# Second attention: gathers in four runs of two a batch, counts in place of GpSimd's drains, positions copied once

## The chip, the core and the metric

The kernel runs on one core of a Trainium2 chip. The metric is the device time of one execution in microseconds, as the median of several runs. TensorE (PE) does the matrix products, VectorE (DVE) and ScalarE (ACT) the elementwise work, GpSimd (POOL) slower elementwise work and the indirect DMAs, SyncE (SP) most of the other DMAs. Each engine runs its own list of instructions in order; semaphores, which are counts that an engine raises and another waits for, are all that orders the engines among each other.

## The reference

Two layers, each an attention and a feed-forward part, with a layer norm behind every part, on 16 sequences of 256 tokens of 128 features:

```python
x = norm(x + attn0(x))     # two-layer input net, 16 heads of 64, banded mask
x = norm(x + moe(x))       # 16 experts, each token goes to its best 4
x = norm(x + attn1(x))     # low-rank corrected projections, 16 heads of 8
x = norm(x + recur(x))     # a state is carried over the 16 sequences

# moe: hidden = gelu(x @ w1[e] + b1[e]); y[e] = hidden @ w2[e] + b2[e]
#      out = sum over the 4 best experts of weight * y
# recur, for each sequence t:
#      f, i = sigmoid(x@wf + c@uf + bf), sigmoid(x@wi + c@ui + bi)
#      c = f * c + i * tanh(x@wc + c@uc + bc)
#   h = tanh(x@wo + c_final@uo + bo)
```

(In `recur` the reference walks over the first axis of a tensor of 16 by 256 by 128: a "batch" below is one of these 16, and the state c is 256 tokens by 128 features.)

## The kernel before

There are three stages. The first attention takes the first 620 us or so. The mixture of experts runs as 144 tiles of 128 rows, each tile for one expert, until about 980 us; its result rows lie in the DRAM tensor `xs`, in the order of the experts. The second attention, with the recurrence, runs from about 980 to 1415 us, and the last norm closes the kernel.

The second attention is written out engine by engine as iterations b = -1 to 17, each of eight **steps** p = 0 to 7, and each step handles two of the 16 heads. Its batches are staggered: in iteration b the scores of batch b + 1 and the exponentials and values of batch b are computed, batch b + 2 is projected, batch b + 3 leaves the second norm (x2), batch b - 1 leaves the third (x3), and batch b - 2 goes through the gates of the recurrence. In a step TensorE computes the transposed scores (L935), ScalarE exponentiates them (L1183), TensorE multiplies with the values (L947, even steps), ScalarE copies the product (`oTc`, L1187), TensorE transposes it back (L967) and VectorE divides. Beside that TensorE computes the plain scores of the next batch (L1018), of which VectorE takes the row maxima (L1512, counted in `max_done`, 16 a batch). The gates are computed in steps 4 and 6 (L1034 to L1038); ScalarE's tanh of the last one (L1208) raises `gate_act`.

GpSimd runs `outputs(b, par)` (L652) once an iteration. In its order:

- `deviations` (L607): waits for VectorE's variances (step 4) and takes a power, L612.
- `fetch(b, par, 0)` (L585): four indirect DMAs, the **gathers** (L598), each of which brings 128 rows from `xs` into the buffer `yk` (three slots); eight of them bring the four expert rows of the 256 tokens of batch b + 5. The row numbers stand in `pos_all`; ahead of each four gathers they are copied into the buffer `posc` (L595), which has two halves of four, and GpSimd waits for that copy by the count `posc_ready`. The first call also copies the weights `gcur`.
- `keep` (L614): waits for x3 and x2 (step 6) and copies them into `x_all` (L618, L622).
- `combine` (L625): waits until ScalarE has weighed batch b + 4's rows in steps 5 and 6 (`weigh`, L1229) and adds them up in three additions (L630, L632, L634) with a drain between them. A drain holds GpSimd until all its earlier work is done.
- `new_state` (L636): waits for `gate_act` and forms the new state c2 in five instructions (L640 to L646) with two drains; then it adds the bias to the recurrence's output (L650).
- `fetch(b, par, 1)`: the other four gathers. They close the iteration on GpSimd and so run while the other engines are in the next one, at its step 4 or so.

Gathers run for b up to 10, since batch 15 is the last. `weigh` of iteration b + 1 reads what `fetch` of iteration b brought. `need_alone` is a wait with an instruction of its own. During the expert tiles `fetch_paced` (L601) issues single gathers of the first three batches of `yk`, a tile or two apart.

Of the kernel before, what the change touches and what calls it, by code (L numbers as in the profile page):

```python
# [112 lines left out]
def build(nc, t, out):  # L113
    ctx = ExitStack()
    with ctx:
        def sb(name, shape, dt=fp32, c=ctx):
            return c.enter_context(nc.sbuf_tensor(name, shape, dt))
# [122 lines left out]
        lora_b = sb("lora_b", [RANK, 4, D], c=e1)  # L240
        e1.close()
        yk = sb("yk", [128, 3, TT * TOPK, D])
        posc = sb("posc", [128, 2, TT * TOPK // 2], u32)
        gcur = sb("gcur", [128, 3, TT * TOPK])
        sums = sb("sums", [128, 2 * TT, D])
        acc, res2 = sums[:, 0:TT, :], sums[:, TT:2 * TT, :]
# [44 lines left out]
        def rows_of(b):  # L291
# [16 lines left out]
            yk_in0 yk_in1 gates_in weighed comb_done var2_ready pow2_ready posc_ready xo_kept h_full fin_dve var3_ready pow3_ready scale_ready h_act fin_ready out_done""".split()  # L308
        s = {n: sem(n) for n in names}


# [24 lines left out]
        def has(b, off):  # L336
            return 0 <= b + off < B if isinstance(b, int) else True
# [161 lines left out]
        def _(pool):  # L499
# [82 lines left out]
                for k in range(2):  # L582
                    pool.wait_ge(s[f"ys_out{k}"], 8 * n)

            def fetch(b, par, half, begin=0, end=TT * TOPK // 2):  # L585

                if has(b, 5):
                    slot, count = (par + 2) % 3, TT * TOPK // 2
                    if begin == 0:
                        need_alone(pool, f"yk_in{half}", 16 * count * (b + 5))  # L590
                        if half == 0:
                            need_alone(pool, "comb_done", b + 3)
                            g.tensor_copy(gcur[:, slot, :], gate_all[:, bass.ds(b + 5, 1), :].rearrange("q o k -> q (o k)")).then_inc(s["gates_in"], 1)
                        first = bass.ds((b + 5) * TT * TOPK + count * half, count)
                        g.tensor_copy(posc[:, half, :], pos_all[:, first]).then_inc(s["posc_ready"], 1)  # L595
                        need_alone(pool, "posc_ready", 2 * (b + 5) + (half + 1))
                    for n in range(begin, end):
                        g.indirect_dma_start(out=yk[:, slot, count * half + n, :], out_offset=None, in_=xs,  # L598
                                             in_offset=bass.IndirectOffsetOnAxis(posc[:, half, n:n + 1], 0)).then_inc(s[f"yk_in{half}"], 16)

            def fetch_paced(b, half, n, tiles):  # L601

                for k in range(TT * TOPK // 2):
                    at_tile(n + k * tiles)
                    fetch(b, b % 3, half, k, k + 1)

            def deviations(b):  # L607

# [16 lines left out]
            def combine(b, par):  # L625

                if has(b, 4):
                    need_alone(pool, "weighed", 2 * (b + 5))
                    y4 = yk[:, (par + 1) % 3, :, :].rearrange("q (i k) d -> q i k d", i=TT)
                    g.tensor_tensor(y4[:, :, 0:2, :], y4[:, :, 0:2, :], y4[:, :, 2:4, :], ALU.add)  # L630
                    g.drain()
                    g.tensor_tensor(acc, y4[:, :, 0, :], y4[:, :, 1, :], ALU.add)  # L632
                    g.drain()
                    g.tensor_tensor(acc, acc, x_all[:, bass.ds((b + 4) * TT, TT), :], ALU.add).then_inc(s["comb_done"], 1)  # L634

            def new_state(b):  # L636

                if has(b, -2) and not (isinstance(b, int) and b >= B):
                    need_alone(pool, "gate_act", b - 1)
                    g.tensor_scalar(tf[:, :], tf[:, :], 1.0, 0.5, ALU.add, ALU.mult)  # L640
                    g.tensor_scalar(ti[:, :], ti[:, :], 1.0, None, ALU.add)
                    g.drain()
                    g.tensor_tensor(c2[:, :], c2[:, :], tf[:, :], ALU.mult)
                    g.tensor_tensor(tg[:, :], tg[:, :], ti[:, :], ALU.mult)
                    g.drain()
                    g.tensor_tensor(c2[:, :], c2[:, :], tg[:, :], ALU.add).then_inc(s["scan_done"], 1)  # L646
                if has(b, -2):
                    need_alone(pool, f"free{GB[0]}", tally[GB[0]].before(b, GB[1] + 1))
                    xo = xo_all[:, bass.ds((b - 2) * TT, TT), :]
                    g.tensor_tensor(xo, xo, bo2[:, :].rearrange("q (o d) -> q o d", o=1).to_broadcast([128, TT, D]), ALU.add).then_inc(s["xo_kept"], 1)  # L650

            def outputs(b, par):  # L652
                deviations(b)
                fetch(b, par, 0)
                keep(b)
                combine(b, par)
                new_state(b)
                fetch(b, par, 1)

            def combine_ahead(b, n):  # L660

# [1048 lines left out]
```

## Time and profile before

| | us |
|---|---|
| median of 3 runs | 1426.08 |
| lowest and highest run | 1421.41, 1426.82 |
| the profiled execution (its span) | 1445.1 |
| TensorE busy in it | 1272.4 (88%) |
| VectorE busy | 1014.5 (70%) |
| ScalarE busy | 931.4 (64%) |
| GpSimd busy | 770.7 (53%) |

The profile is that of one execution, and its time is known by its span alone, from the first to the last instruction; all times of rows count from the start of that span. A row of a timeline gives the start, the duration, the engine, the line of the kernel, the operation, what is written from what, how many instructions were merged, and in brackets how long the engine had been idle before and what it had waited for. The releaser "remote" (in the chain of waits: "another core or an unknown queue") means that the profile has no event of this core that explains the end of the wait. The starts of matrix products are recorded, their ends are modelled.

### The profile page before, as it was taken

What the parts mean: (1) busy time and instruction counts of PE and PEld (TensorE: products, weight loads), DVE (VectorE), ACT (ScalarE), POOL (GpSimd) and SP (SyncE); (2) the same over time, 40 slices, a digit from 0 to 9 for tenths busy, and PEclk for the clock granted to TensorE, in tenths of its full rate; (3) what the DMA queues carried; (4) which work ended last, traced back from release to release, by engine and by line L of the source; (5) the groups of instructions that cost most, each with busy time, mean ns of one, the idle gap of its engine ahead of it and who ended that gap; (6) DMA issues with size and microseconds to landing.
All of it is one profiled execution on the core that took longest, in us unless ns stands there. A gap on an engine that the chain in (4) does not pass through costs nothing.

```text
span 1445.1 us, 36685 instructions
## 1 busy us (share of the span) xinstructions
PE 1272.4 (88%) x9756; PEld 971.6 (67%) x9756; DVE 1014.5 (70%) x3763; ACT 931.4 (64%) x2825; POOL 770.7 (53%) x981
## 2 busy tenths in 40 slices
PE   7999999999999999984899998996787788788973
PEld 3777776777777777764899998993455455455652
DVE  2677777777777777775677776766787677678835
ACT  5878777777777778772465665653565555556644
POOL 1557777777777777775222121235466666664132
PEclk9999999999999999997899999997899989999997
DMA  9612222221112222221222223222323223222102
GB/s 340 206 60 74 73 73 73 73 73 54 47 51 72 69 71 71 73 74 58 62 71 82 77 82 90 81 79 65 80 58 78 67 53 85 58 61 64 36 1 59
DMA packets 149016, 110.98 MB, mean 77 GB/s; under 512 B 12833, under 2 KB 137249, under 8 KB 148770
## 3 DMA queue, kind: packets, MB, share of 16 engines
q1 hardware_dynamic: 139842, 92.45, 22.0%
q0 software_dynamic: 8192, 16.79, 4.1%
q8 instruction: 46, 0.75, 0.2%
q14 instruction: 72, 0.59, 0.1%
q10 hardware_dynamic: 864, 0.39, 0.1%
HBM read 47.27 MB, written 61.93 MB: 76 GB/s over the span
## 4 chain that ended last, share of the span: by engine, by line
PE 60%; DVE 10%; issue 8%; ACT 7%; another core or an unknown queue 4%; DMA 3%; SPq 3%; DVEq 3%; ACTq 1%; POOL 0%; POOLq 0%
PE psum L911 9%; PE psum L922 8%; PE psum L798 6%; PE psum L835 6%; PE psum L853 5%; PE psum L746 4%; PE psum L815 3%; PE psum L753 3%; PE psum L947 3%; PE psum L747 3%; ACT wall L1183 2%; PE psum L935 2%; PE psum L1018 2%; ACT P L1153 2%
## 5 line engine op out<-in xcount | busy, mean ns | idle before, releaser
L554 POOL TENSOR_SCALAR P<-P,rinv 128x192 f32<-128x192 f32 (+1 forms) x384 | 308.5, 816 | 158.7 <-DVE rinv L1335 151.7
L1153 ACT ACTIVATE P<-shifted,least 128x192 f32<-128x192 f32 (+1 forms) x512 | 240.2, 470 | 100.6 <-DVE least L1321 99.1
L1175 ACT ACTIVATE hid<-psum,wA 128x128 f32<-128x128 f32 x576 | 164.4, 368 | 123.8 <-PE psum L911 120.2
L1512 DVE TENSOR_REDUCE mx<-psum 128x2 f32<-128x512 f32 x256 | 165.2, 687 | 66.4 <-PE psum L1018 42.3
L1321 DVE CUSTOM_DVE_ANT_0 shifted<-psum,band 128x192 f32<-128x192 f32 (+1 forms) x512 | 168.9, 385 | 27.5 <-PE psum L798 27.2
L598 POOL DMA_INDIRECT yk<-xs,posc x128 | 125.6, 981 | 107.4 <-DVE wA L1473 57.6
L1183 ACT ACTIVATE wall<-psum 128x1024 f32<-128x1024 f32 x128 | 130.8, 1022 | 65.7 <-PE psum L935 47.5
L911 PE MATMUL psum<-xgT,wA 128*128 128x128 f32 x1152 | 156.0, 279 | 2.0 <-ACT hid L1175 1.4
L922 PE MATMUL psum<-wB,hid 128*128 128x128 f32 x1152 | 152.6, 276 | 0.0
L911 PEld LDWEIGHTS psum<-xgT,wA 128*128 128x128 f32 x1152 | 143.3, 195 | 3.2 <-ACT hid L1175 1.8
L835 PEld LDWEIGHTS psum<-ident,P 128*128 128x128 f32 x1024 | 117.6, 141 | 35.8 <-issue 29.4
L544 POOL DMA_INDIRECT xs<-x1c,pos x120 | 120.3, 1002 | 39.1 <-issue 35.1
L922 PEld LDWEIGHTS psum<-wB,hid 128*128 128x128 f32 x1152 | 140.6, 193 | 0.0
L835 PE MATMUL psum<-ident,P 128*128 128x128 f32 x1024 | 134.9, 275 | 3.6 <-POOL P L554 1.5
L798 PE MATMUL psum<-kT,qT 64*128 64x192 f32 (+1 forms) x1024 | 131.5, 375 | 0.6 <-DVE least L1321 0.6
L853 PE MATMUL psum<-PT,V 128*64 128x256 f32 (+1 forms) x1024 | 111.0, 359 | 0.7 <-DVE PT L1309 0.7
L798 PEld LDWEIGHTS psum<-kT,qT 64*128 64x128 f32 x1024 | 80.2, 186 | 38.6 <-issue 36.9
L1153 ACT ACTIVATION_READ_ACCUMULATOR P<-shifted,least 128x1 f32 x512 | 95.9, 187 | 0.0
L1473 DVE COPY wA<-wall 128x516 f32 x144 | 63.0, 437 | 41.5 <-ACT hid L1175 28.0
L1309 DVE COPY PT<-psum 128x448 f32<-128x448 f32 x128 | 79.1, 618 | 16.9 <-PE psum L853 7.3
L746 PE MATMUL psum<-hT,wg 128*128 (+1 forms) x256 | 88.9, 429 | 1.4 <-ACT kT L1110 0.9
L1476 DVE COPY wB<-wall 128x640 f32 x144 | 74.2, 515 | 20.9 <-DVE yrow L1502 1.5
(261 smaller groups left out, 2537.0 us busy)
## 6 DMA issues: line engine op xcount, KB each, us to landing
xs<-zrow SPq DMA_DIRECT2D x34, 1024.0 KB
xg<-xs SPq DMA_DIRECT2D x144, 64.0 KB, 1.8
xs<-yrow SPq DMA_DIRECT2D x144, 64.0 KB
wall<-in_wall SPq DMA_DIRECT2D x1, 8232.0 KB, 36.3
qkd<-parts SPq DMA_DIRECT2D x64, 96.0 KB
kst<-qkd SPq DMA_DIRECT2D x22, 128.0 KB
qst<-qkd SPq DMA_DIRECT2D x22, 128.0 KB
wall<-qkd SPq DMA_DIRECT2D x20, 128.0 KB
```

The lines of the kernel that those rows point to most:

```text
L554: g.tensor_scalar(x, x, rinv[:, par, n:n + 1], None, ALU.mult).then_inc(s["pn_ready"], 1)
L746: mm(J[:, 0:N], wg[:, r * 128:(r + 1) * 128], tok, start=True, stop=True)
L798: last = mm(bk[:, c0:c0 + w], qT[64 * h:64 * h + 64, p, it * 128:(it + 1) * 128], kT[64 * h:64 * h + 64, p, 0:w], start=True, stop=True)
L835: last = nc.tensor.transpose(bk[:, c0:c0 + 128], P[:, par1, it, h, jt * 128:(jt + 1) * 128], ident[:, :])
L853: last = mm(OTB[64 * h:64 * h + 64, k * N + c0:k * N + N], V[:, jt, r * 128 + 64 * h:r * 128 + 64 * h + 64], PT[:, k, h, keys], start=(jt ...
L911: mm(up(n, f), wA[:, n % 4, f * 128:(f + 1) * 128], xgT[:, n % 4, :], start=True, stop=True).then_inc(s["up_mm"], 1)
L922: last = mm(DN[n % 2][:, 0:D], hid[:, m, f, :], wB[:, m, f * D:(f + 1) * D], start=(f == 0), stop=(f == FC - 1))
L1153: last = sc.activation(P[:, par, it, h, 0:w], shifted[:, par, it, h, 0:w], ACT.Exp, scale=-1.0, bias=least[:, par, n:n + 1], accum_out=row ...
L1175: sc.activation(hid[:, n % 4, f, :], up(n, f), ACT.Gelu, bias=wA[:, n % 4, F + f:F + f + 1]).then_inc(s["hid_ready"], 1)
L1183: sc.activation(pc[:, p % 4, :, :, :].rearrange("q h j n -> q (h j n)"), ST, ACT.Exp, scale=SCALE1).then_inc(s["exps1"], 1)
L1321: v.tensor_tensor_reduce(out=shifted[:, par, it, h, 0:w], in0=bk[:, c0:c0 + w], in1=band[:, it, 0:w], scale=-SCALE0, scalar=3.0e38, op0=AL ...
L1512: v.tensor_reduce(out=mx[:, :, h], in_=SB[(par + 1 + h) % 3].rearrange("q (i n) -> q i n", i=TT), axis=mybir.AxisListType.X, op=ALU.max).t ...
```

## The change

On GpSimd's second attention alone:

- `fetch` takes a range of the eight gathers, and `outputs` calls it four times with two gathers: behind the deviations, behind the new state, behind the combine, and at the end.
- The last two wait for `max_done` at H1 * (b + 2) + 6, the row maxima of step 2 in the next iteration.
- The order is deviations, two gathers, keep, new state, two gathers, combine, two gathers, the bias of the recurrence's output (now `keep_outputs`), wait, two gathers. Before, it was deviations, four gathers, keep, combine, new state with that bias, four gathers.
- `rows_wanted` copies all eight row numbers and the weights at once at the beginning of an iteration; `posc` has three slots of eight.
- In `combine` and `new_state` each drain is replaced: the instruction ahead of it raises a count (`sum_part`, `gated_part`), and GpSimd waits for it.

```diff
-        posc = sb("posc", [128, 2, TT * TOPK // 2], u32)
+        posc = sb("posc", [128, 3, TT * TOPK], u32)
...
+            def rows_wanted(b, par):
+                if has(b, 5):
+                    slot = (par + 2) % 3
+                    need_alone(pool, "comb_done", b + 3)
+                    g.tensor_copy(gcur[:, slot, :], gate_all[:, bass.ds(b + 5, 1), :]...).then_inc(s["gates_in"], 1)
+                    g.tensor_copy(posc[:, slot, :], pos_all[:, bass.ds((b + 5) * TT * TOPK, TT * TOPK)]).then_inc(s["posc_ready"], 1)
+
+            def fetch(b, par, begin, end):
                 if has(b, 5):
                     slot, count = (par + 2) % 3, TT * TOPK // 2
...
+                    need_alone(pool, "posc_ready", b + 6)
                     for n in range(begin, end):
-                        g.indirect_dma_start(out=yk[:, slot, count * half + n, :], out_offset=None, in_=xs,
-                                             in_offset=bass.IndirectOffsetOnAxis(posc[:, half, n:n + 1], 0)).then_inc(s[f"yk_in{half}"], 16)
+                        if n % count == 0:
+                            need_alone(pool, f"yk_in{n // count}", 16 * count * (b + 5))
+                        g.indirect_dma_start(out=yk[:, slot, n, :], out_offset=None, in_=xs,
+                                             in_offset=bass.IndirectOffsetOnAxis(posc[:, slot, n:n + 1], 0)).then_inc(s[f"yk_in{n // count}"], 16)
...
-                    g.tensor_tensor(y4[:, :, 0:2, :], y4[:, :, 0:2, :], y4[:, :, 2:4, :], ALU.add)
-                    g.drain()
-                    g.tensor_tensor(acc, y4[:, :, 0, :], y4[:, :, 1, :], ALU.add)
-                    g.drain()
+                    g.tensor_tensor(y4[:, :, 0:2, :], y4[:, :, 0:2, :], y4[:, :, 2:4, :], ALU.add).then_inc(s["sum_part"], 1)
+                    need_alone(pool, "sum_part", 2 * (b + 1) + 1)
+                    g.tensor_tensor(acc, y4[:, :, 0, :], y4[:, :, 1, :], ALU.add).then_inc(s["sum_part"], 1)
+                    need_alone(pool, "sum_part", 2 * (b + 1) + 2)
...
             def outputs(b, par):
+                rows_wanted(b, par)
                 deviations(b)
-                fetch(b, par, 0)
+                fetch(b, par, 0, 2)
                 keep(b)
+                new_state(b)
+                fetch(b, par, 2, 4)
                 combine(b, par)
-                new_state(b)
-                fetch(b, par, 1)
+                fetch(b, par, 4, 6)
+                keep_outputs(b)
+                if has(b, 5):
+                    need_alone(pool, "max_done", H1 * (b + 2) + 6)
+                fetch(b, par, 6, 8)
```

## Rows read from the trace of the kernel before

**Rows 1.** The waits, 1040 to 1300 us: total, times, longest.
```profile
ACT oTc L1187 <- remote: 29.6, 11, 4.3
DVE mx L1512 <- remote: 14.7, 8, 3.5
```

**Rows 2.** ScalarE in order of time, batches with gathers.
```profile
1080.43 0.38 ACT L1190 ACTIVATE oT<-psum 128x256 f32<-128x256 f32 x1
...
1208.41 1.02 ACT L1183 ACTIVATE wall<-psum 128x1024 f32<-128x1024 f32 x1 [0.24 <-PE psum L935]
1212.64 0.60 ACT L1201 ACTIVATE parts<-psum 128x512 bf16<-128x512 f32 x1 [1.05 <-PE psum L975]
1215.84 0.44 ACT L1194 ACTIVATE v<-psum 128x128 f32<-128x128 f32 x2
1217.25 1.02 ACT L1183 ACTIVATE wall<-psum 128x1024 f32<-128x1024 f32 x1 [0.96 <-PE psum L935]
1222.59 0.38 ACT L1187 ACTIVATE oTc<-psum 128x256 f32<-128x256 f32 x1 [4.32 <-remote]
1223.58 1.03 ACT L1183 ACTIVATE wall<-psum 128x1024 f32<-128x1024 f32 x1
1227.05 1.00 ACT L1183 ACTIVATE wall<-psum 128x1024 f32<-128x1024 f32 x1
1230.69 0.38 ACT L1187 ACTIVATE oTc<-psum 128x256 f32<-128x256 f32 x1 [2.63 <-remote]
1232.75 1.02 ACT L1183 ACTIVATE wall<-psum 128x1024 f32<-128x1024 f32 x1
...
1295.96 0.41 ACT L1190 ACTIVATE oT<-psum 128x256 f32<-128x256 f32 x1
```

**Rows 3.** TensorE in order of time: the product that step 4's oTc copies.
```profile
1217.57 1.07 PE L947 MATMUL psum<-wall,v 128*32 128x256 f32 x16 [0.36 <-DVEq L1596]
```

**Rows 4.** GpSimd in order of time, the same batch.
```profile
1206.89 1.26 POOL L630 TENSOR_TENSOR yk<-yk 128x512 f32<-128x512 f32 x1 [2.36 <-ACT yk L1229]
1208.97 0.73 POOL L632 TENSOR_TENSOR sums<-yk 128x256 f32<-128x256 f32 x1 [0.81 <-issue]
1210.63 0.40 POOL L640 TENSOR_SCALAR tf<-tf 128x256 f32<-128x256 f32 x1
1213.57 0.73 POOL L646 TENSOR_TENSOR c<-c,tg 128x256 f32<-128x256 f32 x1
1216.59 1.06 POOL L598 DMA_INDIRECT yk<-xs,posc  x1 [0.82 <-POOL posc L595]
1220.45 0.94 POOL L598 DMA_INDIRECT yk<-xs,posc  x1 [0.30 <-issue]
1222.48 1.04 POOL L612 TENSOR_TENSOR rstd<-ve,minus_half 128x4 f32<-128x4 f32 x1 [1.08 <-DVE ve L94]
1224.65 1.03 POOL L598 DMA_INDIRECT yk<-xs,posc  x1 [0.83 <-POOL posc L595]
```

**Rows 5.** ScalarE in order of time, a stretch in which no gather runs.
```profile
1307.27 1.00 ACT L1183 ACTIVATE wall<-psum 128x1024 f32<-128x1024 f32 x1
1310.80 1.01 ACT L1183 ACTIVATE wall<-psum 128x1024 f32<-128x1024 f32 x1
1312.63 1.02 ACT L1183 ACTIVATE wall<-psum 128x1024 f32<-128x1024 f32 x1 [0.27 <-PE psum L935]
1321.34 1.02 ACT L1183 ACTIVATE wall<-psum 128x1024 f32<-128x1024 f32 x1 [0.76 <-PE psum L935]
1325.57 1.02 ACT L1183 ACTIVATE wall<-psum 128x1024 f32<-128x1024 f32 x1
```

**Rows 6.** VectorE in order of time: maxima of step 2, x3 of step 6.
```profile
1215.64 1.28 DVE L1512 TENSOR_REDUCE mx<-psum 128x2 f32<-128x512 f32 x2
1227.21 0.60 DVE L1563 TENSOR_SCALAR x3c<-sums,mv,rstd 128x128 f32<-128x128 f32 x2
```

**Rows 7.** The head of the profile's page.
```profile
span 1445.1 us, 36685 instructions
```

More of the change, by code:

```diff
@@ L307, in build @@
             qkd_out stk zeros_out nm_ready x2_ready x2_kept x3_ready x3_kept gate_act scan_done
-            yk_in0 yk_in1 gates_in weighed comb_done var2_ready pow2_ready posc_ready xo_kept h_full fin_dve var3_ready pow3_ready scale_ready h_act fin_ready out_done""".split()
+            yk_in0 yk_in1 gates_in weighed sum_part comb_done gated_part var2_ready pow2_ready posc_ready xo_kept h_full fin_dve var3_ready pow3_ready scale_ready h_act fin_ready out_done""".split()
         s = {n: sem(n) for n in names}
@@ L583, in stored @@
                     pool.wait_ge(s[f"ys_out{k}"], 8 * n)
-            def fetch(b, par, half, begin=0, end=TT * TOPK // 2):
+            def rows_wanted(b, par):
+                if has(b, 5):
+                    slot = (par + 2) % 3
+                    need_alone(pool, "comb_done", b + 3)
+                    g.tensor_copy(gcur[:, slot, :], gate_all[:, bass.ds(b + 5, 1), :].rearrange("q o k -> q (o k)")).then_inc(s["gates_in"], 1)
+                    g.tensor_copy(posc[:, slot, :], pos_all[:, bass.ds((b + 5) * TT * TOPK, TT * TOPK)]).then_inc(s["posc_ready"], 1)
+            def fetch(b, par, begin, end):
                 if has(b, 5):
                     slot, count = (par + 2) % 3, TT * TOPK // 2
[L589 to L596, printed above, removed]
+                    need_alone(pool, "posc_ready", b + 6)
                     for n in range(begin, end):
-                        g.indirect_dma_start(out=yk[:, slot, count * half + n, :], out_offset=None, in_=xs,
-                                             in_offset=bass.IndirectOffsetOnAxis(posc[:, half, n:n + 1], 0)).then_inc(s[f"yk_in{half}"], 16)
+                        if n % count == 0:
+                            need_alone(pool, f"yk_in{n // count}", 16 * count * (b + 5))
+                        g.indirect_dma_start(out=yk[:, slot, n, :], out_offset=None, in_=xs,
+                                             in_offset=bass.IndirectOffsetOnAxis(posc[:, slot, n:n + 1], 0)).then_inc(s[f"yk_in{n // count}"], 16)
             def fetch_paced(b, half, n, tiles):
@@ L604, in fetch_paced @@
                     at_tile(n + k * tiles)
-                    fetch(b, b % 3, half, k, k + 1)
+                    if half == 0 and k == 0:
+                        rows_wanted(b, b % 3)
+                    first = TT * TOPK // 2 * half + k
+                    fetch(b, b % 3, first, first + 1)
             def deviations(b):
@@ L639, in new_state, with keep_outputs @@
                     need_alone(pool, "gate_act", b - 1)
[L640 to L645, printed above, removed]
+                    g.tensor_scalar(tf[:, :], tf[:, :], 1.0, 0.5, ALU.add, ALU.mult).then_inc(s["gated_part"], 1)
+                    g.tensor_scalar(ti[:, :], ti[:, :], 1.0, None, ALU.add).then_inc(s["gated_part"], 1)
+                    need_alone(pool, "gated_part", 4 * (b - 2) + 2)
+                    g.tensor_tensor(c2[:, :], c2[:, :], tf[:, :], ALU.mult).then_inc(s["gated_part"], 1)
+                    g.tensor_tensor(tg[:, :], tg[:, :], ti[:, :], ALU.mult).then_inc(s["gated_part"], 1)
+                    need_alone(pool, "gated_part", 4 * (b - 2) + 4)
                     g.tensor_tensor(c2[:, :], c2[:, :], tg[:, :], ALU.add).then_inc(s["scan_done"], 1)
+            def keep_outputs(b):
                 if has(b, -2):
```

## The prediction

> **What bounds the kernel now.** I read the waits of the second attention first, then ScalarE's order of time in a batch that gathers and in one that doesn't, then GpSimd's in the same batch, and last who released what.
>
> Over 1040 to 1300 us the longest wait of ScalarE, 29.6 us ahead of the copy oTc in 11 places, and one of VectorE's longest, 14.7 us ahead of the row maxima in 8, have no releaser that the profile can name [rows 1]. Both wait for TensorE. In order of time [rows 2] the exponentials of a batch's eight steps (two heads each, called step 0 to 7) run unheld from step 0 at 1208.41 to step 4 at 1217.25. Then oTc of step 4 comes at 1222.59, 4.32 us idle before it, although the product that it copies stood at 1217.57 and took 1.07 us [rows 3]. The same happens in step 6 (oTc at 1230.69, idle 2.63).
>
> GpSimd's rows name the cause [rows 4]. Its four gathers run from 1216.59 to 1220.45 (start of the last), and the next four from 1224.65 on; oTc of step 4 is released 2.14 us after the start of the fourth. What TensorE signalled in the first 0.65 us of a run still gets through: step 4's exponential begins at 1217.25, 0.66 after the first gather. What it signals later is held until 2.15 us after the last gather's start. So I read a **hold**: while a run of gathers lasts, TensorE's counts don't reach the others. With gathers 1.29 us apart ((1220.45 - 1216.59) / 3), a run of four holds from 0.65 to 6.0 us after its start, 5.4 us, and a run of two would hold 1.29 + 2.15 - 0.65 = 2.8 us.
>
> The price in time: step by step, the gathering batch takes 8.84 (step 0 to 4), 6.33 (4 to 5), 3.47 (5 to 6), 5.70 (6 to 7) and about 2.2 to the next step 0, 26.6 us; from 1080.43 to 1295.96 eight batches take 26.94 each [rows 2]. Without a run the same stretches take 8.71, 4.23, 3.47 (taken from the gathering batch, where nothing is held there), 3.53 and 1.83: 21.8 us [rows 5]. Holds cost 2.1 in step 4 and 2.2 in step 6, the rest is 0.5: **some 4.8 of 26.6 us a batch**.
>
> **The change, part by part.** The eight gathers of a batch stay eight, each of about 0.95 us on GpSimd. Four runs of two hold 4 x 2.8 = 11.2 us a batch, against 2 x 5.4 = 10.8 before. What counts is not the sum but what of each hold meets an engine with other work. I call the runs (i) behind the deviations, (ii) behind the new state, (iii) behind the combine, (iv) behind the count of row maxima of the next batch's step 2, and count from step 4's exponential as 0.
>
> *Run (iv)* replaces the first run of four. The maxima of step 2 end at 1216.92 [rows 6], so it can start where the old one did (1216.59), unless GpSimd comes later; its hold ends 2.6 us sooner, at about 2.7 instead of 5.34. Step 5's exponential then comes at 3.3 to 4.45, against 6.33 now and 4.23 unheld. The wait for the maxima stands last in GpSimd's batch; behind it are only the next copies and deviations, whose input comes at 5.2 (1222.48 - 1217.25), so nobody waits for it. The gathers of (iv) are weighed only in step 6, some 6 us after they land.
>
> *Run (i)* replaces the second. The deviations' power takes 1.04, now starts 5.23 behind step 4 and won't be later. The two copies and the wait for the position copy (1222.48 + 1.04 to 1224.65, 1.1 us) move ahead, so its gathers start at 5.5 to 6.5, hold from 6.2 to 9.9 at most. Step 6's exponential (at 6.8 to 7.9) has its input before. oTc behind it is held up to 1.0, but what follows it waits for TensorE's next gates anyway: 0.1 to 0.6.
>
> *Run (ii)* is new in its place. The last x3 now ends at 10.56 (1227.21 + 0.60 - 1217.25) and up to 1.4 sooner when the holds are short; GpSimd copies x3 and x2 (1.1), makes the new state, 3.67 (1210.63 to 1213.57 + 0.73), and gathers from 14.3 to 14.9 on, some 1.5 to 2 us into the next batch's step 0 (3.3 + 3.47 + 4.13 + 1.83 = 12.7 to 12.85). The hold lies at 15.0 to 18.3 over step 1, whose parts would come at 12.85 + 4.23 = 17.1 (1212.64 - 1208.41) and come at 18.3, or at 19.1 where the row of maxima ahead of them is held too: **1.2 to 2.0**, passed on, since VectorE's subtraction and maxima follow from it.
>
> *Run (iii)* follows the combine, 3.74 (1206.89 to 1210.63), at 20.5 to 21.3, and holds to 23.9 or 24.7 over step 3. The v copy (7.43 behind step 0, with 1.6 of run (ii): 21.9) comes 2.0 to 2.8 late; step 4's exponential now waits 0.96 beyond it, which covers that much: **1.0 to 1.8** [rows 2].
>
> Together a batch takes 8.71 + 1.6 + 1.0 to step 4, 3.3 to step 5 (what (iii) delayed, (iv) needn't again), 3.47, 3.53 + 0.6, and 1.83: 24.1; with the late ends of (ii) and (iii) and of (iv), 25.7. I take **24.9**.
>
> *Counts for drains.* Four drains go, four waits on an own count come. A wait on an own count costs 0.82 to 0.83 ahead of each run now (the brackets at 1216.59 and 1224.65) [rows 4]; drained neighbours are 0.81 apart after the sum of yk (1206.89 + 1.26 to 1208.97) while the new state's five instructions with both drains take 3.67, so those are short. So a count costs between -0.7 and +0.8, GpSimd at most 3 us a batch. It hides while GpSimd waits for VectorE (in this walk 2.7 us from the end of (iv) to the deviations, 1.5 from the end of (i) to x3); beyond that it moves (ii) and (iii) back, whose bounds stand above. I take 0. *Positions once*: one copy of 0.18 and one wait of 0.82 fewer, inside (i). *New state sooner, combine later*: the state is wanted in step 4, the sum acc too; acc now stands 2.2 us behind step 0 (1210.63 - 1208.41) and would stand 7.6 behind it (20.4 - 12.8), against a reader behind step 4, at 8.7 or later. Nobody waits; if that gap of 1 to 4 us were gone, VectorE's norms would come late by what lacks.
>
> The page "SBUF — State Buffer" of the Trainium skill (SBUF: two separate sides) says the engines' ports and the DMAs' are disjoint and neither slows the other. By it the unnamed waits would not come from gathers; the second rival is that. The release 2.14 us behind the run speaks against it.
>
> **Sum.** Eight batches from 1080 to 1296 gain 26.9 - 24.9 = 2.0 each, 16.0 us. The first gathering batches have no new state and two cheaper holds; with four they may lose what the last one gains: 0. The span of the profiled execution is 1445.1 [rows 7], 1.3% above the median of 1426.08; 16.0 x 0.987 = 15.8, so 1426.1 - 15.8 = **1410 us**.
>
> **Rivals.**
> 1. *Short holds vanish.* If a run of two shortens each idle wait by 2 x 1.29 = 2.6 and (ii) and (iii) meet work enough, step 4 keeps 1.7 of idle and step 6 none; a batch falls by 4 to 4.5: 8 x 4.2 = 34 and something from the other gathering batches, 1426 - 38 = 1388. For it: 2.63 in step 6 is just gone. Against it: steps 0 to 3 have waits below 1 us only, so nothing there hides 2.8. Chance 0.15.
> 2. *No effect.* The holds follow the eight gathers and not their grouping (11.2 against 10.8), and what (i) and (iv) give back, (ii) and (iii) take: 1426, give or take 7. That is also what comes out if the waits have another cause, or if GpSimd, by then with little idle time, runs (iii) and (iv) together as one run of four, so that the change doesn't do what it says. Chance 0.22.
> 3. *Slower.* Steps 0 to 3 are a tight exchange between TensorE, ScalarE and VectorE, unheld today. If (ii) and (iii) cost their whole 2.8 each there, the batch stands at 21.8 + 5.6 + 0.6 + 0.6 = 28.6, 1.7 more than 26.9; times 8, and half of that in the early batches: 1426 + 17 = 1443. It decides from the point where (ii) and (iii) together cost over 4.0 us a batch. Against it: step 4's 0.96 cover and the overlap of (iii) with (iv). Chance 0.16.
>
> **How the numbers follow.** Forecast (1397 to 1419) 0.47, the rivals 0.15, 0.22 and 0.16. Faster by over 0.5% (below 1419; half a per cent is about what a measurement of this kernel can tell from no change): 0.47 + 0.15 = 0.62; within: 0.22; slower: 0.16. The range takes the bounds of the batch, 24.1 to 25.7 (1404 to 1417), half of the first rival's side (1390) and most of the third's (1436); some 2 in 10 stay outside.
>
> **What would show it.** Steps 4 to 5 near 3.5 and 6 to 7 near 4; unnamed waits ahead of oTc well under 29.6 us, and new ones in steps 1 and 3, ahead of parts and v; releases still about 2.1 us behind the last gather, now of two. The period of step 0 to step 0 shows the sum. Wrong would be: runs that merge, holds that stay 5 us, or a GpSimd that is late for the deviations.

## The result, and the profile after

The kernel after takes 1416.81 us (median of 9 runs, 1415.26 to 1422.59), the kernel before 1426.78 in the same comparison: a ratio of 0.9943, with a 95% interval of 0.9922 to 0.9964 (reckoned from all runs, so it isn't the ratio of the two medians). A second comparison, on another occasion, gave 1421.93 us and 0.9965 (0.9945 to 0.9984). The change gains between a third and six tenths of a per cent, 5 to 10 us. 1410 was forecast: the direction was right, the 16 us were too many.

| | before, profile of the prediction | before, 2nd and 3rd profile | after, 1st and 2nd profile |
|---|---|---|---|
| span, us | 1445.1 | 1423.5, 1425.2 | 1420.8, 1419.5 |
| a batch that gathers (mean of 8) | 26.94 | 24.56, 24.54 | 23.72, 23.49 |
| waits with no named releaser, 1040 to 1300 us | 44.3 ahead of oTc and the maxima | none | none |

The execution of before that the prediction read is longer than all of the timed ones shown here (the highest is 1434.71). The step that failed is visible in the middle column already, so the profile after is read beside a second profile of before.

First the waits of the second attention, kernel after, 1040 to 1300 us (engine, line, releaser: us in total, times, longest). They answer [rows 1].

```profile
ACT wall L1198 <- PE psum L950: 40.9, 46, 3.4
POOL rstd L618 <- DVE ve L94: 28.8, 11, 8.9
...
PE psum L1033 <- DMA qst<-qkd: 12.1, 8, 2.2
```

The same view of the kernel before, second profile:

```profile
ACT wall L1183 <- PE psum L935: 45.5, 47, 3.5
...
POOL sums L632 <- issue: 20.2, 11, 2.5
...
PE psum L1018 <- DMA qst<-qkd: 15.5, 8, 2.9
```

No wait "remote" stands in either. What stands there instead is a wait that the prediction's trace hardly had (0.4 us, once, from 1040 to 1270 us): TensorE waits for the DMA that brings the stack of q and k, qst, back from HBM.

ScalarE in a batch of the kernel after answers [rows 2]: exponentials (wall), and the copy that makes parts, from which q and k go out.

```profile
1194.70 0.60 ACT L1216 ACTIVATE parts<-psum 128x512 bf16<-128x512 f32 x1 [1.05 <-PE psum L990]
...
1196.36 0.41 ACT L1205 ACTIVATE oT<-psum 128x256 f32<-128x256 f32 x1
1196.98 1.02 ACT L1198 ACTIVATE wall<-psum 128x1024 f32<-128x1024 f32 x1 [0.22 <-PE psum L950]
...
1199.21 1.02 ACT L1198 ACTIVATE wall<-psum 128x1024 f32<-128x1024 f32 x1 [0.86 <-PE psum L950]
...
1203.44 1.02 ACT L1198 ACTIVATE wall<-psum 128x1024 f32<-128x1024 f32 x1
...
1206.93 1.00 ACT L1198 ACTIVATE wall<-psum 128x1024 f32<-128x1024 f32 x1
...
1210.54 1.01 ACT L1198 ACTIVATE wall<-psum 128x1024 f32<-128x1024 f32 x1
...
1212.34 1.03 ACT L1198 ACTIVATE wall<-psum 128x1024 f32<-128x1024 f32 x1 [0.24 <-PE psum L950]
...
1215.49 1.02 ACT L1198 ACTIVATE wall<-psum 128x1024 f32<-128x1024 f32 x1 [1.83 <-PE psum L950]
...
1217.83 0.60 ACT L1216 ACTIVATE parts<-psum 128x512 bf16<-128x512 f32 x1 [1.05 <-PE psum L990]
```

Steps 4 to 5 take 4.23, 5 to 6 3.49, 6 to 7 3.61: all unheld, as in [rows 5]. The wait is between steps 0 and 1 (1212.34 to 1215.49). SyncE's and TensorE's rows of the same batch tell why: the parts are written out (qkd), the loads of the stack begin once these writes have landed, and the next scores (L1033) wait for the last load.

```profile
1197.93 2.60 SPq L439 DMA_DIRECT2D qkd<-parts  x4
1202.47 0.25 SPq L446 DMA_DIRECT2D qst<-zeros  x1
...
1206.72 0.48 SPq L456 DMA_DIRECT2D qst<-qkd  x1
...
1214.41 0.61 PE L1033 MATMUL psum<-kst,qst 128*128 128x256 bf16 x4 [1.20 <-DMA qst<-qkd]
1214.86 0.60 PE L950 MATMUL psum<-qst,kst 128*128 128x256 bf16 x4
...
1216.35 0.59 PE L990 MATMUL psum<-x2T,cwqk 128*128 128x256 f32 x2
```

TensorE works in order, so behind those scores stand the scores of step 1 (L950) and the product (L990) of which the next parts are copied. That closes a **loop**: from the end of one copy of the parts (1195.30) 19.1 us to the scores, 4.0 more to the end of the next copy (1218.43). A period of the second attention is the round trip of q and k by way of HBM and about 4.2 us behind it.

GpSimd, the same stretch, answers [rows 4]:

```profile
1193.43 1.27 POOL L636 TENSOR_TENSOR yk<-yk 128x512 f32<-128x512 f32 x1
1194.88 0.76 POOL L638 TENSOR_TENSOR sums<-yk 128x256 f32<-128x256 f32 x1 [0.18 <-POOL yk L636]
...
1196.78 0.97 POOL L601 DMA_INDIRECT yk<-xs,posc  x1 [0.15 <-issue]
1198.05 0.96 POOL L601 DMA_INDIRECT yk<-xs,posc  x1 [0.30 <-issue]
1199.03 0.73 POOL L659 TENSOR_TENSOR wall<-wall,bo 128x256 f32 x1
1199.92 0.96 POOL L601 DMA_INDIRECT yk<-xs,posc  x1 [0.16 <-issue]
```

Runs (iii) and (iv) are practically one run of four, with one addition between them; the wait for the maxima is mostly met when GpSimd comes to it. A wait on a count costs 0.18 where a drain cost up to 2.5 us (the row of before above: 20.2 in 11 places).

### The profile page after: what moved, and what is told of

Read it like the earlier page. It is cut to its first block, busy times and chain, and to the rows that moved or that the text cites. A ratio compares the mean times of both kernels' runs of the same rounds, so it can differ in the third digit from the quotient of the medians.

```text
span 1420.8 us, 36750 instructions
## 1 busy us (share of the span) xinstructions
PE 1262.2 (89%) x9756; PEld 972.4 (68%) x9756; DVE 1019.9 (72%) x3763; ACT 930.6 (65%) x2825; POOL 772.0 (54%) x965
## 3 DMA queue, kind: packets, MB, share of 16 engines
q1 hardware_dynamic: 139842, 92.45, 22.6%
## 4 chain that ended last, share of the span: by engine, by line
PE 25%; DMA 11%; SPq 7%; DVE 5%; issue 2%; DVEq 1%; ACT 1%; ACTq 0%
PE psum L926 9%; PE psum L937 8%; DMA qst<-qkd 5%; DMA wall<-qkd 3%; SPq L454 3%; DMA qkd<-parts 2%; SPq L439 2%; SPq L456 1%; PE psum L1033 1%; PE psum L914 1%; PE psum L950 1%; DVE mx L1527 1%; DVE parts L1594 1%; PE psum L989 1%; DVE rest L1588 1%
## 5 line engine op out<-in xcount | busy, mean ns | idle before, releaser
L868 PEld LDWEIGHTS psum<-PT,V 128*64 128x64 f32 x1024 | 68.7, 138 | 30.8 <-issue 8.9
```

What stands on the lines that cost most here:

```text
L868: last = mm(OTB[64 * h:64 * h + 64, k * N + c0:k * N + N], V[:, jt, r * 128 + 64 * h:r * 128 + 64 * h + 64], PT[:, k, h, keys], start=(jt ...
```

## The experiments

One table for all. "Landing" is the time from the end of ScalarE's copy of the parts to the last landing of that batch's stack, from the landings that the trace records; "period" the distance of the oT copies; both are means over the eight batches from the third oT to the eleventh. A dash: not evaluated.

| kernel | median, us | ratio to before (95%) | landing | period |
|---|---|---|---|---|
| before, 2nd profile | 1426.06 | 0.9984 (0.9965 to 1.0004) | 20.25 | 24.56 |
| before, 3rd profile | one run, 1427.03 | - | 20.13 | 24.54 |
| after, 1st profile | 1416.81 | 0.9943 (0.9922 to 0.9964) | 19.48 | 23.72 |
| after, 2nd profile | 1421.93 | 0.9965 (0.9945 to 0.9984) | 19.21 | 23.49 |
| two runs of four, counts and order kept | 1423.02 | 0.9971 (0.9952 to 0.9991) | 19.51, 19.59 | 23.78, 23.85 |
| four runs, old order | 1426.56 | 0.9985 (0.9964 to 1.0007) | 20.06 | 24.23 |
| four runs alone (drains, old order) | 1419.29 | 0.9944 (0.9924 to 0.9964) | 19.58 | 23.72 |
| after with drains | 1424.49 | 0.9981 (0.9966 to 0.9996) | 20.04 | 24.42 |
| after without the wait for the maxima | 1418.56 | 0.9952 (0.9930 to 0.9975) | 19.47 | 23.67 |
| eight in one run | 1415.17 | 0.9930 (0.9907 to 0.9953) | 19.12 | 23.72 |
| two and six | 1418.60 | 0.9947 (0.9928 to 0.9966) | 19.28 | 23.48 |
| no gathers | 1408.17 | 0.9853 (0.9823 to 0.9883) | 18.42 | 22.82 |
| loads late | 1462.93 | 1.0242 (1.0211 to 1.0272) | 21.83 | 26.97 |
| loads early | 1415.67 | 0.9914 (0.9889 to 0.9939) | 18.68 | 23.27 |
| eight in one run, loads early | 1415.66 | 0.9928 (0.9904 to 0.9951) | 18.53 | 24.38 |
| two and six, loads early | 1411.22 | 0.9893 (0.9868 to 0.9918) | 18.22 | 23.37 |

**Was the profiled execution typical?** The kernel before, twice more, without an edit.

> The kernel before, unchanged, with a new profile. Theory A (the profiled execution was not typical): its unnamed waits of 44.3 us (29.6 ahead of oTc, 14.7 ahead of the row maxima) were larger than in most executions; a new execution near the median of 1426.8 shows a period of the second attention near 25 us where gathers run, not 26.9, and less than half of the unnamed waits. Theory B (the holds are typical): the new profile shows a period of 26.5 to 27 again and some 44 us of unnamed waits, and the gain that the trace promised was lost elsewhere, outside the second attention. Time 1426.8 by both.

> The kernel before once more, for a third profile. If the unnamed waits of 44 us belong to that one execution: none or few of them, a period near 24.5, a span near 1424. If they come and go with the profile: some again, with a span above 1430.

Both new profiles lie at the median, show none of the unnamed waits and a period of 24.5. Theory A holds. The granted clock says the same: in each row the stretch, the busy times and the granted share of full speed (PEclk, third from the end). The execution that the prediction read:

```profile
1080.00:1260.00 180.00, 142.35 (x1162) 94.27 (x1158) 128.32 (x387) 102.25 (x217) 115.94 (x154) 0.92 0.29 69
```

The second profile of before:

```profile
1080.00:1260.00 180.00, 146.37 (x1283) 101.29 (x1284) 144.89 (x431) 114.15 (x240) 129.43 (x170) 0.99 0.32 76
```

In the first one TensorE did less in the same time, at a granted clock of 0.92 in place of 0.99: part of the time between two steps there was run at the lower of the two levels (1.2 in place of 2.4 GHz), behind the idle time of the holds.

**Do runs of gathers hold TensorE's counts at all?** All eight of a batch in one run at the end of GpSimd's batch.

```diff
-                fetch(b, par, 0, 2)
                 keep(b)
                 new_state(b)
-                fetch(b, par, 2, 4)
                 combine(b, par)
-                fetch(b, par, 4, 6)
                 keep_outputs(b)
-                if has(b, 5):
-                    need_alone(pool, "max_done", H1 * (b + 2) + 6)
-                fetch(b, par, 6, 8)
+                fetch(b, par, 0, 8)
```

> The kernel after with all eight gathers of a batch in one run at the end of GpSimd's batch. Theory H (a run of gathers holds TensorE's counts from 0.65 us behind its first start to 2.15 us behind its last): one hold of 7 x 1.29 + 2.15 - 0.65 = 10.5 us a batch, a period of 26 us or more, unnamed waits of ScalarE of 5 us and longer; 1440 or more. Theory R (round trip): no hold; the stack lands at 20 to 20.5 us behind the parts because eight gathers lie beside its transfers, a period of 24.2 to 24.7, 1420 to 1428, and no unnamed waits.

The hold would have cost 10.5 us a batch. GpSimd's first and last gather of one run, then ScalarE in the same stretch:

```profile
1187.33 1.09 POOL L601 DMA_INDIRECT yk<-xs,posc  x1 [0.16 <-issue]
...
1196.38 0.94 POOL L601 DMA_INDIRECT yk<-xs,posc  x1 [0.30 <-issue]
```

```profile
1189.93 1.02 ACT L1193 ACTIVATE wall<-psum 128x1024 f32<-128x1024 f32 x1 [0.22 <-PE psum L945]
...
1191.91 1.02 ACT L1193 ACTIVATE wall<-psum 128x1024 f32<-128x1024 f32 x1 [0.62 <-PE psum L945]
1193.24 0.38 ACT L1197 ACTIVATE oTc<-psum 128x256 f32<-128x256 f32 x1 [0.30 <-PE psum L957]
1195.14 0.47 ACT L1214 ACTIVATE tf<-psum,gcol 128x256 f32<-128x256 f32 x1 [1.52 <-PE psum L1045]
...
1196.01 1.03 ACT L1193 ACTIVATE wall<-psum 128x1024 f32<-128x1024 f32 x1
```

While eight gathers are being issued, step 4's oTc waits 0.30 us and the gate behind it 1.52, both for a named releaser (in the kernel after that gate waits up to 1.5 us as well). The hold as a property of a run of gathers has fallen; the kernel is about as fast as after, not 23 us slower. Theory R was also too dear here: the stack landed at 19.1 and not at 20 or later.

**Is the round trip the bound?** Three kernels: the gathers gone, the loads later, the loads sooner. In the first, `fetch` and ScalarE's wait for its rows run only for the batches fetched ahead.

```diff
-                if has(b, 5):
+                if has(b, 5) and isinstance(b, int) and b < -1:
...
-                need(act, f"yk_in{half}", 16 * count * (b + 5))
+                if isinstance(b, int) and b < 0:
+                    need(act, f"yk_in{half}", 16 * count * (b + 5))
```

> The kernel after without the 96 gathers of the second attention's loop (12 batches; the rows that already lie there are weighed instead). Theory R (round trip): the period is the time from the copied parts of q and k until their stack has landed again by way of HBM (19.5 us in the kernel after, 20.25 in the kernel before) plus 4.2 us; without gathers it lands as in the last batches that gather nothing, at 18.2 to 18.5, the period falls from 23.7 to 22.4-22.7, some 1.2 us in 12 batches: 1401 to 1406. Theory H (holds, as predicted): a batch falls to the unheld 21.8, 1.9 us in 12 batches: 1391 to 1397. If gathers cost nothing by now: 1415 to 1419.

The landing fell to 18.4 as said, the period to 22.82 (22.2 to 22.8 in six of the batches), the time to 1408, a little short of the forecast.

```diff
                     sp.dma_start(qst[load][MROW:MROW + NPART, :, :].rearrange("q (e h) n -> q e (h n)", e=2), no_maxima).then_inc(s["stk"], 16)
+                    need_alone(sp, "stk", 16 * NSTK * (b + 2) + 16)
```

> The kernel after, with one wait more on the way of the stack: SyncE waits until the zeros of the row maxima have landed before it issues the loads of q and k. By theory R every microsecond of it stands in the period: the loads start some 1.5 to 2 us later, the stack lands at 21 to 21.5 us behind the parts, the period is 25.2 to 25.7, and over some 14 batches the time is 1436 to 1447. If the round trip had room (another chain sets the period): 1415 to 1421.

The landing came 2.4 us later, the period 3.3, the time 41 to 46 us (20 to 30 had been expected): every microsecond of delay stands in the period, and more. TensorE's wait in this kernel (1040 to 1270 us), and the granted clock of its batches:

```profile
PE psum L1034 <- DMA qst<-qkd: 21.1, 6, 3.9
```

```profile
1080.00:1260.00 180.00, 145.51 (x1152) 99.30 (x1153) 124.89 (x376) 102.46 (x207) 112.73 (x145) 0.89 0.28 64
```

At a mean of 0.89 in place of 0.99 more of the time runs at the lower level, and the steps behind a long wait are slower:

```profile
1216.88 1.03 PE L1034 MATMUL psum<-kst,qst 128*128 128x256 bf16 x4 [3.34 <-DMA qst<-qkd]
```

These scores took 0.61 us in the kernel after. From them to the end of the next copy (1222.23) pass 5.35 us in place of 4.0, and that is the rest. In the third, k's parts are written first and counted apart:

```diff
-                for w in range(2):
+                for w in (1, 0):
                     for e in range(2):
-                        sp.dma_start(qkd[w, e].rearrange("a r n -> r a n"), parts[64 * e:64 * e + 64, :, w * N:(w + 1) * N]).then_inc(s["qkd_out"], 16)
+                        sp.dma_start(qkd[w, e].rearrange("a r n -> r a n"), parts[64 * e:64 * e + 64, :, w * N:(w + 1) * N]).then_inc(s["kkd_out" if w else "qkd_out"], 16)
...
-                if pair == 0:
-                    need_alone(sp, "qkd_out", 64 * (b + 3))
+                if w == 1 and pair == 0:
                     need_alone(sp, "st_full", 8 * b)
+                    need_alone(sp, "kkd_out", 32 * (b + 3))
+                if w == 0 and pair == 0:
+                    need_alone(sp, "qkd_out", 32 * (b + 3))
```

All loads of k then go ahead of all of q, and the zeros ahead of q's last.

> The kernel after, with k's parts written out before q's and counted apart, so that the loads of k's rows of the stack start when k's writes have landed, and q's rows follow. Theory R (the round trip by way of HBM sets the period): the loads start at 5.8 instead of 7.2 us behind the parts, the stack lands 1.2 to 1.4 us sooner, period 22.4, over some 14 batches 1398 to 1402. If the DMA engines and not the issue set the landing: 0 to 0.5 us sooner, 1410 to 1417. If the round trip is not what sets the period (holds, TensorE or ScalarE): 1415 to 1419 in spite of a sooner landing.

The landing came 0.5 to 0.8 us sooner instead of 1.2 to 1.4, and of that the period kept 0.2 to 0.45: the steps behind the landing took 4.60 in place of 4.24. So the forecast of 1398 to 1402 was missed by far. The round trip is the bound by a narrow margin; other chains are less than a microsecond behind it. The run of eight says the same: its stack landed 0.1 to 0.4 us sooner than that of after, and its period of 23.72 was no shorter.

**Which part of the change pays?** Each part undone alone, and the split alone. In order: two runs of four again; the new state behind the combine again; drains in place of the counts; no wait for the maxima; and before with only the split, its wait for the maxima and the single position copy (after with the second and third edit together).

```diff
-                fetch(b, par, 0, 2)
+                fetch(b, par, 0, 4)
                 keep(b)
                 new_state(b)
-                fetch(b, par, 2, 4)
                 combine(b, par)
-                fetch(b, par, 4, 6)
                 keep_outputs(b)
-                if has(b, 5):
-                    need_alone(pool, "max_done", H1 * (b + 2) + 6)
-                fetch(b, par, 6, 8)
+                fetch(b, par, 4, 8)
```

> The kernel after, with the gathers in two runs of four again (behind the deviations and at the end of the batch, no wait for the maxima); counts, order and the single position copy stay. Theory A with the split as the cause of the gain: 1424 to 1428, the whole gain of 10 us gone, and unnamed waits ahead of oTc come back. Rival (the counts and the order bring the gain, the split nothing): 1415 to 1419.

> The kernel with two runs of four gathers, counts and the new order, for a second profile. Theory R: if this execution lies at the upper level (1422 to 1428), its stack lands later than in the first profile (19.5), at 20 or more; at the lower level 19.5 again. No unnamed waits in either case. If the two runs of four did hold TensorE's counts, the upper level would show them.

Two profiles, at 1418.3 and 1423.3 us, and neither has an unnamed wait; the landing is 19.5 and 19.6, so the guess that the longer execution lands later was wrong. The two differ ahead of the second attention: the first oT stands at 1029.1 in one and 1033.5 in the other. In the second attention the split is worth 0.1 to 0.4 us a batch. In time 1423.0 lies between the two medians of after and before; it doesn't tell the split's part better than that.

```diff
                 keep(b)
-                new_state(b)
                 fetch(b, par, 2, 4)
                 combine(b, par)
                 fetch(b, par, 4, 6)
+                new_state(b)
                 keep_outputs(b)
```

> The kernel after, with four runs of two, but the new state behind the combine as before. If the order of GpSimd's work brings the gain (the new state stands sooner for the steps that read it): 1421 or more. If order does not matter, as the prediction took it: 1415 to 1419.

```diff
-                    g.tensor_scalar(ti[:, :], ti[:, :], 1.0, None, ALU.add).then_inc(s["gated_part"], 1)
-                    need_alone(pool, "gated_part", 4 * (b - 2) + 2)
+                    g.tensor_scalar(ti[:, :], ti[:, :], 1.0, None, ALU.add)
+                    g.drain()
```

(the other three drains likewise)

> The kernel after with GpSimd's four drains of a batch in place of the counts. As the prediction took it, what they cost hides in GpSimd's waits and nothing on the path changes: 1415 to 1419. If a GpSimd that is sooner carries part of the gain: 1420 to 1424. By theory R only what the four runs then meet of the stack's transfers could move it: within 3 us of 1417.

With the order or the counts undone nothing measurable of the gain (old order) or a fifth of a per cent (drains) is left, and both stacks land at 20.0 again. The prediction had both at nothing. The loss is likely and not certain: both intervals overlap that of after's second comparison (0.9945 to 0.9984), and each kernel has one profile, of an execution at the slow end of its own (1429.38 and 1427.79 us). GpSimd's waits in the kernel with drains, 1040 to 1300 us, and in after:

```profile
POOL c L649 <- issue: 14.3, 10, 2.1
POOL sums L638 <- issue: 5.6, 10, 1.5
```

```profile
POOL sums L638 <- POOL yk L636: 2.0, 11, 0.2
POOL c L649 <- POOL ti L647: 1.8, 10, 0.2
```

With the smaller rows of each kernel that is some 14 us more in ten batches, and it moves the gathers: in a middle batch the last six of after start at 1.5, 2.8, 4.6, 5.9, 10.4 and 11.7 us behind the parts, with drains at 3.2, 4.5, 6.3, 7.6, 10.8 and 12.2. The batches differ (the next one with drains has 1.2, 2.5, 4.8, 6.0, 10.7 and 12.0), so the runs don't show that these places are what costs.

```diff
                 keep_outputs(b)
-                if has(b, 5):
-                    need_alone(pool, "max_done", H1 * (b + 2) + 6)
                 fetch(b, par, 6, 8)
```

> The kernel after without the wait for the row maxima ahead of the last run of gathers, so that this run follows the one ahead of it at once. The wait costs GpSimd little (2 waits, 5.7 us at the longest, in the after trace). By theory R only the run's place beside the stack's transfers counts; without the wait it comes up to 2 us sooner, at 3.5 to 5.5 us behind the parts in place of 4.6 to 6.0: within 3 us of 1417. If the wait keeps the run off something, as its place suggests: 1421 or more.

Within 3 us of after, as said: the wait costs and gives nothing that can be seen.

> The kernel before with the split alone: four runs of two and the single position copy, drains in place of the counts, the new state behind the combine. If the split carries the gain: 1415 to 1419. If the counts and the order carry it: 1424 to 1428.

Here drains and the old order together, which each took the gain away from after, leave it whole (1419.3; landing 19.58). So the parts don't add up. In a middle batch of this kernel the gathers start at -1.5, -0.3, 5.7, 7.1, 10.4, 11.7, 15.3 and 16.6 us behind the parts; with counts and the old order they start at -1.9, -0.6, 5.4, 6.7, 10.4, 11.8, 15.4 and 16.7 in one batch, almost the same places, and still the stack lands half a microsecond later. So the places of the gathers are not all that counts. The traces divide the landing further (means over the same eight batches; profiles in order where there are two):

| kernel | copy of the parts to the first write's issue | end of the last load's issue to the last landing |
|---|---|---|
| no gathers | 2.41 | 6.66 |
| eight in one run | 2.44 | 7.21 |
| after | 2.68, 2.46 | 7.25, 7.33 |
| two runs of four | 2.42, 2.48 | 7.42, 7.39 |
| four runs alone | 2.65 | 7.54 |
| after with drains | 2.86 | 7.54 |
| four runs, old order | 3.20 | 7.64 |
| before, 2nd and 3rd | 2.87, 2.85 | 7.87, 7.80 |

The last column is where gathers lie beside the transfers of the stack. The one ahead of it is no matter of DMAs: behind ScalarE's copy VectorE makes two more parts, the last by a subtraction (L1594), and SyncE writes when that is done. VectorE is slower where GpSimd does elementwise work beside it. The old order, then the four runs alone:

```profile
1219.38 0.73 POOL L638 TENSOR_TENSOR sums<-yk 128x256 f32<-128x256 f32 x1 [0.18 <-POOL yk L636]
1219.47 0.67 DVE L1537 SCALAR_TENSOR_TENSOR mrest<-mx,nmx 128x16 f32<-128x16 f32 x1
...
1226.53 0.73 POOL L652 TENSOR_TENSOR c<-c,tg 128x256 f32<-128x256 f32 x1 [0.18 <-POOL tg L650]
1226.71 1.10 DVE L1594 TENSOR_TENSOR parts<-rest,parts 128x512 bf16<-128x512 f32 x1
```

```profile
1216.12 0.18 DVE L1537 SCALAR_TENSOR_TENSOR mrest<-mx,nmx 128x16 f32<-128x16 f32 x1
...
1222.10 0.72 DVE L1594 TENSOR_TENSOR parts<-rest,parts 128x512 bf16<-128x512 f32 x1
```

In all 18 profiles, from the third oT on, that subtraction takes 0.69 to 0.73 us in the 146 places where GpSimd is idle or issues a gather, and 1.02 in the mean of the 52 where GpSimd does elementwise work. The old order's half microsecond against the four runs alone lies before the first write (3.20 - 2.65). Of the 0.85 us between the landings of before and after, 0.3 lie there and 0.5 in the last column. Which of the gathers costs most in that column, the runs don't separate.

**Place the gathers by this reading.** Two behind the deviations, six in one run at the end of the batch (-1 to 6 us from the parts), without and with the early loads; and the eight in one run with the early loads. The kernel after was profiled again beside them.

```diff
                 fetch(b, par, 0, 2)
                 keep(b)
                 new_state(b)
-                fetch(b, par, 2, 4)
                 combine(b, par)
-                fetch(b, par, 4, 6)
                 keep_outputs(b)
-                if has(b, 5):
-                    need_alone(pool, "max_done", H1 * (b + 2) + 6)
-                fetch(b, par, 6, 8)
+                fetch(b, par, 2, 8)
```

> The kernel after with two gathers behind the deviations and the other six in one run at the end of GpSimd's batch. If the number of runs or the run of two is what pays: 1420 to 1427. By theory R: with none in the stack's last stretch but two, as in the kernel after and in the one with eight in one run (19.1 to 19.5): 1413 to 1418.

> The kernel with all eight gathers in one run at the end of GpSimd's batch and with k's rows loaded as soon as k's writes have landed. By theory R the two add up: the eight land 0.36 us sooner than after's, the early loads 0.8 sooner, so the stack at 18.2 to 18.4 us behind the parts, as without gathers; the period 22.6 to 22.9; 1406 to 1412. If another chain sets the period below 23.3: 1412 to 1416.

> The same placing of the gathers (two, then six) with k's rows loaded as soon as k's writes have landed. In the kernel with eight in one run and early loads ScalarE waited for gathered rows (9.0 us in 4 places), because the last of them came too late to be weighed; six end 2.6 us sooner. By theory R the landing of 18.5 then gives a period of 22.6 to 23.1: 1406 to 1411. If another chain sets the period at 23.3 and above: 1412 to 1417.

> The kernel after, unchanged, with a new profile. Theory R: the stack lands at 19.3 to 19.6 us behind the parts, the period is 23.5 to 23.8 where no clock drop falls into it; an execution near the median of 1416.8 differs from the one of 1422.59 by its late batches and its end (a batch of 26.4 us and an end of 50.3 there against 22.4 and 47 in other profiles), not by the gathering batches.

Two and six is as fast as after with half the runs. Eight with early loads had its stack at 18.5 and still a period of 24.4: the last rows came too late to be weighed. ScalarE's wait for them, and in the last kernel, where it is nearly gone, the wait that is next (both 1040 to 1265 us):

```profile
ACT yk L1245 <- DMA yk<-xs,posc: 9.0, 4, 2.6
```

```profile
PE psum L951 <- DMA qst<-mrow: 9.5, 5, 3.1
```

Two and six with early loads takes 1411.22 us, a ratio of 0.9893 to before, where after in the same comparison has 0.9965: the intervals don't meet, so it beats both kernels. Its stack lands first of all kernels (18.2), but its period of 23.37 is above the 22.6 to 23.1 expected, since TensorE now waits for another DMA, the rows of maxima. The second profile of after agrees with the loop (19.21 and 23.49), and its late batches are no shorter than the first one's, against what was expected: one of 25.1 stands where 26.3 stood.

## Why the prediction was right or wrong

- **The base of the sum: wrong.** The batch of 26.9 us and the 44 us of unnamed waits [rows 1, 2] were read rightly, but they belong to that one execution. The prediction noted that its span stood 1.3% above the median, and answered with the factor 0.987, as if the surplus were spread evenly. It sat in the very stretch to be forecast: 26.94 against 24.55 there is 19 us in eight batches, and the span's surplus over the second profile is 21.6.
- **The hold: wrong as a rule.** The 2.14 us behind the last gather [rows 2, 4] were there, but the link to the gathers was inferred from time alone. A run of eight holds nothing. What held the counts in that execution stays open: it came up in 1 of 18 profiles, and nothing that was tried brought it back.
- **The new batch of 24.9: wrong by 1.2 to 1.4 us** (23.72 and 23.49). Its terms (i) to (iv) are holds that no other profile shows. The unheld 21.8 taken as floor [rows 5] was too low as well, since the round trip sets at least 18.4 + 4.2 = 22.6. The held batches hid it, as they gave the stack time to land, but the trace of the prediction shows it right behind them: from 1295.96 [rows 2] the oT copies stand 22.55 and 22.58 apart, and TensorE waits for the stack, whose third buffer lies in `wall`. The 21.8 were put together from stretches between which that wait is missing.

```profile
1318.51 0.41 ACT L1190 ACTIVATE oT<-psum 128x256 f32<-128x256 f32 x1
...
1336.09 0.61 PE L1018 MATMUL psum<-wall 128*128 128x256 bf16 x4 [1.80 <-DMA wall<-qkd]
...
1341.09 0.41 ACT L1190 ACTIVATE oT<-psum 128x256 f32<-128x256 f32 x1
```

- **The sum.** 2.0 us a batch were forecast; the typical profiles give 24.55 - 23.72 = 0.83 and 24.55 - 23.49 = 1.06, so 6.6 to 8.5 us in eight batches. The two comparisons gave 10 and 5. The spans of these profiles differ by 2.7 to 5.7 only, as other stretches differ too: the end behind the last oT took 50.4 and 48.8 us in after, 46.8 and 48.5 before. The upper bound of 25.7 doesn't come out of its terms either: the late ends add 0.4, 0.8 and 1.15 to 24.0, which makes 26.4.
- **Counts for drains at 0: too low, as far as one profile and overlapping intervals tell.** That GpSimd has room was right (28.8 us of waits for the deviations in after). But GpSimd's time decides where its gathers and its elementwise work fall in the round trip. The bound of 0.81 for a drain came from one row of [rows 4]; typical are 1.8 (20.2 in 11 places).
- **New state sooner, combine later, at 0: too low in the same way.** No reader was seen to wait; but in the old order GpSimd's combine and new state fall beside VectorE's work on the maxima and the parts, and the first write goes out 0.5 to 0.7 us later than in after.
- **Wait for the maxima, nobody waits: right.** Positions once was never run alone.
- **Rivals.** Rival 2 (no effect) was given for another cause of the waits, and that part of it came true, as did its last condition, that runs (iii) and (iv) come together as one; the gain then came from a shorter round trip, which none of the cases had. Rivals 1 and 3 fell with the hold.

The page "SBUF — State Buffer" of the Trainium skill (SBUF: two separate sides) says that a DMA doesn't slow an engine. The run of eight agrees: from 1040 to 1300 us ScalarE's longest wait for TensorE is 2.1 us there, where after has 3.4, and none is unnamed. The page "DMA: Bandwidth & Descriptors" of the Trainium skill (Queues, rings and completion order) says that a DMA engine takes turns between the queues that have work for it; that the last load of the stack lands 6.66 us behind its issue without gathers in the other queue, and 7.1 to 7.9 with them, fits that. The turns themselves no run here shows.

## What to carry to other kernels

Look where a profiled execution lies among the timed ones before its waits are priced; if it is longer than all of them, take another profile, for its surplus can sit in the very stretch that you price, as it did here. When waits vanish, ask which loop closes next, and follow each transfer that leaves for HBM and comes back until you have the length of its round. An engine with idle time still decides when its DMAs start and what its own work runs beside, so an edit that only makes it sooner is not worth nothing.

## What the runs showed that was not expected

- One execution of the kernel before held TensorE's counts for several microseconds at a time with no releaser on record; 17 other profiles of it and its variants show none. SyncE was out of step there too: five of its loads were issued in 0.02 us or less, within 0.2 us of a hold's end (1140.76, 1196.49, 1222.44, 1222.47 and 1248.27); none in the other profiles took less than 0.24. So it wasn't TensorE's counts alone.
- A drain of GpSimd idled 1.8 us on average and 2.5 at the longest between two sums of yk, where a wait on an own count took 0.18. From the second profile of before:

```profile
1213.70 1.26 POOL L630 TENSOR_TENSOR yk<-yk 128x512 f32<-128x512 f32 x1
1217.40 0.73 POOL L632 TENSOR_TENSOR sums<-yk 128x256 f32<-128x256 f32 x1 [2.43 <-issue]
1218.36 0.73 POOL L634 TENSOR_TENSOR sums<-sums,x_all 128x256 f32<-128x256 f32 x1 [0.23 <-issue]
```

The first of the two drains is the dear one, 2.43 against 0.23; the last gather had been issued at 1211.69 and taken 0.94. That it waits for what the gathers left is possible, and not shown.
- VectorE's last subtraction of the parts took 0.69 us beside GpSimd's gathers and 1.02 in the mean beside its elementwise work. That is how GpSimd's order reaches a loop in which GpSimd has no part.
- A round trip that is 2.4 us longer made a period 3.3 us longer, because the granted clock fell from 0.99 to 0.89 with TensorE's idle time.
